# Sliding-window attention: the head sums are copied at a step's end and turned a step later, GpSimd forms the input of the third norm's root, and first chunks are masked by an addition

## The chip, the cores and the metric

The kernel runs on one core of a Trainium2 chip. Its engines, as the profile names them, are TensorE (PE, with its weight loads as PEld), VectorE (DVE), ScalarE (ACT), GpSimd (POOL) and SyncE (SP, which issues most DMAs). Each engine runs its own list of instructions in order; semaphores make one wait for another. The metric is the device time of one execution in microseconds.

## The reference

Two blocks of a small transformer on 4096 tokens of 128 channels. The change lies in one part of the second block, attention with 16 heads of 8 channels, chunks of 128 queries, each of which sees a window of 128 keys out of its own chunk and the one before:

```python
def sliding_attn(x, Wqkv, Wo):
    ...
    kk = jnp.concatenate([kp, kc], axis=3)   # previous chunk's keys (zeros for the first), own chunk's
    vv = jnp.concatenate([vp, vc], axis=3)
    scores = jnp.einsum('bhcqd,bhckd->bhcqk', qc, kk) / np.sqrt(Wd_)
    mask = (kidx <= W + j) & (kidx >= j + 1) & ((kidx >= W) | (cidx > 0))
    scores = jnp.where(mask[None, None], scores, jnp.finfo(scores.dtype).min)
    attn = jax.nn.softmax(scores, axis=-1)
    out = jnp.einsum('bhcqk,bhckd->bhcqd', attn, vv)
    return linear(out, Wo)
...
x = x + sliding_attn(rmsnorm(x, w_rms_attn), Wqkv, Wo)
x = x + glu_ffn(rmsnorm(x, w_rms_ffn), Wgate, Wup, Wout)
```

`rmsnorm` divides by the root of the mean square plus 1e-6; the one ahead of `glu_ffn` is the "third norm" here (x3 in the code). The tokens form two sequences of 2048 in the kernel, so that 2 of the 32 chunks are first chunks, with no chunk before them.

## The kernel before

The program is written out by hand for each engine. Attention works on 32 chunks; a chunk has four units of four heads, so there are N = 128 units. In the loop over steps j, step j brings in units 2j and 2j+1; a unit passes the engines in turn, each stage in the step that the loop's numbers give it:

- `scores` (PE, L857) multiplies queries by keys into one of two pairs of PSUM banks.
- `softmax_input` (DVE) copies the previous chunk's scores over the own chunk's where the mask says so (L1747, a predicated copy; for a first chunk the tile NGT, filled with -1e30, takes the place of the previous scores) and takes the negative row maximum (L1751).
- `exps` (ACT, L1210, four instructions) forms the exponentials; `weights_turn` (PE, L867) transposes them, `turned` (ACT, L1221) copies them out of PSUM, and GpSimd multiplies them by a mask (L579).
- `weighted` (PE, L883, L885, L886) multiplies them by the values, into PSUM bank 6, which holds the weighted values and the sums of a whole chunk, four units.

Once per chunk the sums are finished: `sums_copied` (ACT, L1203) copies bank 6 into the tile OT, `sums_turn` (PE, L895) transposes OT into bank 7, `heads_out` (DVE, L1760 and L1762) divides by the sums, `heads_turn` (PE, L900) transposes the heads, `turned_heads` (DVE, L1738) copies them, `out_proj` (PE, L904) multiplies by Wo, `residual` (DVE, L1767) adds the result to x, and `x3_statistics` (DVE, L1772, L1774) takes the moments for the third norm. After every eighth chunk `root_input` (DVE, L1309, L1311, L1313) forms the mean square plus epsilon of a quarter of the tokens, and GpSimd's `root` (L468) takes its power of -0.5.

There is one bank 6, so a chunk's first `weighted` waits until the chunk before has been copied out of it:

```python
def weighted(i):
    ...
    if hq == 0 and c >= 1:
        pe.wait_ge(ot_copied, c)
```

For chunk c the last `weighted` stands in step 2c+4 and the copy in step 2c+5; the first `weighted` of chunk c+1 stands in step 2c+5 too. Of the steps, the odd ones up to 67 hold a copy of sums. The feed-forward stage (`ff_turn`, `gate_up`, L919 and L920) follows; its first pieces stand among the last steps.

Of the kernel before, what the change touches and what calls it, by code (L numbers as in the profile page):

```python
# [5 lines left out]
P = 128  # L6
# [4 lines left out]
ALU = mybir.AluOpType  # L11
# [72 lines left out]
def build(nc, x, mat0, mat1, mat2, cols, rows, w2s, bqk, b1s, moe_w1, moe_w2, moe_b2, ids, out):  # L84
# [19 lines left out]
    with ExitStack() as ctx:  # L104
        def sb(name, shape, dt=F32):
            return ctx.enter_context(nc.sbuf_tensor(name, shape, dt))
# [174 lines left out]
        aoT = [BIG[:, o + P * i:o + P * i + P] for i in range(2)]  # L281
        assert o + 2 * P <= 4 * NTOK
        ot_copied, o_turned, zero_bank = sem("ot_copied"), sem("o_turned"), sem("zero_bank")
        NGT_t = sb("NGT", [P, HQ * P])
        NGT = NGT_t[:, :].rearrange("p (h k) -> p h k", h=HQ)
        PSQ = [PS[:, 2 * r:2 * r + 2, :].rearrange("p b (h k) -> p (b h) k", h=2) for r in range(2)]
        zero_col = cst[:, 4:5]
        BLT, G2 = sb("BLT", [P, E]), sb("G2", [P, NT, E])
        NM = sb("NM", [P, 2, HQ])
        RC = sb("RC", [P, NH])  # L290
        q_in, k_in = [sem(f"q_in{i}") for i in range(RP)], [sem(f"k_in{i}") for i in range(RP)]
        s_ready, d_ready, p_ready = sem("s_ready"), sem("d_ready"), sem("p_ready")
# [54 lines left out]

        N = NT * NQ

        STEPS = N // 2 + 5  # L350


        EARLY_ROWS = 40
# [104 lines left out]
        def _(pool):  # L458
# [3 lines left out]
            def root(of, q):  # L462
                sl = slice(0, 1) if of == "slots" else quarter(q)
                pool.wait_ge(var_ready, root_no(of, q))
                if of == "x1n":
                    nc.gpsimd.tensor_tensor(RS2[:, sl], VE2[:, sl], MH[:, sl], ALU.pow).then_inc(rs2_ready, 1)
                dst = RS1 if of in ("x", "x1") else RS
                nc.gpsimd.tensor_tensor(dst[:, sl], VE[:, sl], MH[:, sl], ALU.pow).then_inc(rstd_ready, 1)  # L468

            nc.gpsimd.memset(XT[:, :, 0:1], 0.0).then_inc(fills, 1)  # L470
            nc.gpsimd.memset(XN[:, :, C:C + 1], 1.0).then_inc(fills, 1)
            nc.gpsimd.memset(VN[:, :, :, DH:DHP], 1.0).then_inc(fills, 1)
# [129 lines left out]
        def _(pe):  # L602
# [321 lines left out]
            for j in range(STEPS):  # L924
                for i in units_at(2 * j):
                    scores(i)
                if chunk_at(j, 6) is not None:
                    heads_turn(chunk_at(j, 6))
                for i in units_at(2 * j - 3, 2 * j - 2):
                    weights_turn(i)  # L930
                if chunk_at(j, 5) is not None:
                    sums_turn(chunk_at(j, 5))
                if chunk_at(j, 6) is not None:
                    out_proj(chunk_at(j, 6))
                for i in units_at(2 * j + 1):
                    scores(i)
                for i in units_at(2 * j - 6, 2 * j - 5):
                    weighted(i)
                if j == N // 2 + 2:
                    pe.wait_ge(p_ready, N)  # L940
                    pe.wait_ge(pts_ready, N)
                    ff_turn(0)
                if j == N // 2 + 3:
                    gate_up(0, range(2))
# [47 lines left out]
        def _(act):  # L992
# [244 lines left out]

            for j in range(STEPS):
                for i in units_at(2 * j - 1):
                    exps(i)  # L1240
                if chunk_at(j, 5) is not None:
                    sums_copied(chunk_at(j, 5))
                for i in units_at(2 * j - 3):
                    turned(i)
                for i in units_at(2 * j):
                    exps(i)
                for i in units_at(2 * j - 2):
                    turned(i)
                if j == N // 2 + 1:
                    scale_x3(0)  # L1250
                if j == N // 2 + 3:
                    ff_turned(0)
                    scale_x3(1)
# [29 lines left out]
        def _(dve):  # L1283
# [89 lines left out]
            def constants():  # L1373
                dve.wait_ge(ld_small, 16 * 6)
                dve.wait_ge(act_pre, 3)
                st(V.tensor_scalar(col_t[:, 0:1], col_t[:, 4:5], 0.5, 0.5, ALU.mult, ALU.add))
                st(V.tensor_scalar(cst[:, 0:1], co["bg"], 0.5, None, ALU.mult))
                st(V.tensor_scalar(cst[:, 1:2], co["bd"], 0.5, None, ALU.mult))
                st(V.memset(NGT_t[:, :], NEG))
                dve.wait_ge(ld_m0, 16)  # L1380
                st(V.tensor_reduce(col_t[:, 5:6], m0["slotT"], AX_X, ALU.add))
                st.wait()
                st(V.tensor_scalar(col_t[:, 6:7], col_t[:, 2:3], 0.1, None, ALU.add))
                st(V.tensor_copy(DEC[:, :], col_t[:, 0:1].broadcast_to([P, GW])))
                V.tensor_scalar(col_t[:, 3:4], col_t[:, 5:6], 1.0 / SLOTS, None, ALU.mult).then_inc(col_ready, 2)
                st.wait()
                st(V.reciprocal(col_t[:, 7:8], col_t[:, 6:7]))
                st.wait()
                st(V.tensor_scalar(ro["b2"], ro["b2"], col_t[:, 7:8], None, ALU.mult))
                V.tensor_scalar(W2S[:, :], W2S[:, :], col_t[0:64, 7:8], None, ALU.mult).then_inc(col_ready, 1)  # L1390
                dve.wait_ge(pre_mm, 1)
                V.tensor_tensor(B1S[:, :], B1S[:, :], bank[2][0:64, 0:1], ALU.add).then_inc(pre_ready, 1)
                dve.wait_ge(fills, 3)

            st(V.memset(cst[:, 4:5], 0.0))
            st(V.memset(cst[:, 13:14], 0.5))
# [124 lines left out]
            V.tensor_tensor(sn_t, z_t, n_t, ALU.add).then_inc(slot_dve, 1)  # L1521

            dve.wait_ge(ld_m2, 16)
            V.tensor_scalar(BLR[:, :], m2["router"], co["rln_s"], None, ALU.mult).then_inc(col_ready, 1)
            gvd_weights = M2[:, p2["Wg"][0]:p2["Wd"][1]]
            V.tensor_scalar(gvd_weights, gvd_weights, co["w_mix"], None, ALU.mult).then_inc(col_ready, 1)
# [213 lines left out]
            def softmax_input(i, turned=None):  # L1740
# [3 lines left out]
                if i >= 2:  # L1744
                    dve.wait_ge(p_ready, i - 1)
                prev, cur = PSQ[r][:, :, 0:P], PSQ[r][:, :, P:2 * P]
                st(V.copy_predicated(cur, maskp, NGT if first else prev))  # L1747
                if turned is not None:
                    turned_heads(turned)
                st.wait()  # L1750
# [18 lines left out]
            def x3_statistics(c):  # L1769

                dve.wait_ge(x3_done, c + 1)
                st(V.bn_stats(ST[:, c, :], XN[:, c, 0:C]))  # L1772
                st.wait()
                st(V.bn_aggr(MV[:, c, :], ST[:, c, :]))  # L1774
                if c % QT == QT - 1:
                    st.wait()
                    q = c // QT
                    root_input("x3", q, quarter(q), None, RMS_EPS)

            V.memset(bank[6][:, :], 0.0).then_inc(zero_bank, 1)  # L1780
            for j in range(STEPS):
                for i in units_at(2 * j):
                    softmax_input(i, chunk_at(j, 6))
                if 2 * j >= N and chunk_at(j, 6) is not None:
                    turned_heads(chunk_at(j, 6))
                if chunk_at(j, 5) is not None:
                    heads_out(chunk_at(j, 5))
                if chunk_at(j, 6) is not None:
                    residual(chunk_at(j, 6))
                for i in units_at(2 * j + 1):  # L1790
                    softmax_input(i)
                if chunk_at(j, 6) is not None:
                    x3_statistics(chunk_at(j, 6))
            dve.wait_ge(x3_done, NT)
            V.memset(cst[:, 9:10], 0.0).then_inc(phase_done, 1)

# [123 lines left out]
```

## Time and profile before

| what | us |
|---|---|
| median of 3 runs (793.30 to 796.46) | 795.38 |
| the profiled execution's own time | 796.43 |
| its span in the trace | 794.6 |
| busy in it: PE | 631.4 |
| busy in it: DVE | 542.6 |
| busy in it: ACT | 464.6 |
| busy in it: POOL | 421.0 |

The span is the stretch from the first to the last instruction of the profiled execution. Engines run side by side, so their busy times overlap; a stage is bound by the chain of waits in it, not by the sum. The attention loop takes about a third of the span, from 275.4 us (its first scores) to about 532 us.

### The profile page before, as it was taken

Reading aid. Unit: us, or ns where it says so; the run is one execution under the profiler, and the core shown is the slowest. Engines: PE = TensorE matmul, PEld = TensorE weight load, DVE = VectorE, ACT = ScalarE, POOL = GpSimd, SP = SyncE. Lnnn points to the kernel's source line nnn. Section 1 sums busy time; section 2 is a strip of 40 time slices with the busy share of each in tenths; the row PEclk is TensorE's granted clock in tenths of the full one; section 3 lists DMA queues with packets and bytes.
Section 4 is the critical chain, followed back from the end, with each engine's and each line's share of the span. In section 5 each row is a group of like instructions: output and inputs, shape, how many; then the busy total and the mean of one; then the engine's idle time right before and its main releaser. Section 6 shows DMA issues by size and latency. Waiting matters only on the chain.

```text
span 794.6 us, 16707 instructions
## 1 busy us (share of the span) xinstructions
PE 631.4 (79%) x5346; PEld 451.7 (57%) x5346; DVE 542.6 (68%) x1507; ACT 464.6 (58%) x1184; POOL 421.0 (53%) x385
## 2 busy tenths in 40 slices
PE   0588866878596388989877888898999999999950
PEld 0344454755353255656555665654566699999950
DVE  6989973764976478998898889856555444434328
ACT  2533303366487489978977898974342365565530
POOL 4875100490277789988987777755000055555430
PEclk9888976577788779998999999999999999999985
DMA  8053200000034985554445860002000022222239
GB/s 284 24 119 81 54 28 0 0 1 0 11 113 144 214 190 92 93 78 59 68 76 87 111 98 2 2 2 106 1 0 1 21 70 70 73 69 69 73 90 271
DMA packets 77796, 58.53 MB, mean 74 GB/s; under 512 B 6688, under 2 KB 73760, under 8 KB 77472
## 3 DMA queue, kind: packets, MB, share of 16 engines
q1 hardware_dynamic: 73312, 48.69, 27.9%
q0 software_dynamic: 4416, 8.99, 4.0%
q8 instruction: 37, 0.61, 0.4%
q14 instruction: 31, 0.25, 0.1%
HBM read 34.82 MB, written 22.83 MB: 73 GB/s over the span
## 4 chain that ended last, share of the span: by engine, by line
PE 27%; ACT 15%; DVE 13%; issue 8%; DMA 4%; POOL 1%; DVEq 1%; SPq 0%; POOLq 0%; ACTq 0%
ACT SM L1210 8%; PE PS L979 5%; PE PS L987 5%; DVE PS L1747 4%; DMA y_by_choice<-BIG,DSTI 3%; PE PS L958 3%; DVE NM L1751 3%; PE PS L919 3%; PE PS L920 3%; ACT SM L1221 2%; PE PS L895 2%; DVE ACC L1849 2%; ACT BIG L1203 2%; DVE RC L1760 1%; PE PS L966 1%
## 5 line engine op out<-in xcount | busy, mean ns | idle before, releaser
L1210 ACT ACTIVATE SM<-PS,NM 128x128 f32<-128x128 f32 x512 | 148.6, 387 | 42.4 <-DVE NM L1751 42.3
L598 POOL DMA_INDIRECT y_by_choice<-BIG,DSTI x72 | 69.3, 962 | 149.0 <-DVE BIG L1843 137.1
L579 POOL TENSOR_TENSOR SM<-SM,M 128x512 f32<-128x512 f32 x77 | 97.8, 1275 | 24.2 <-ACT SM L1221 23.3
L468 POOL TENSOR_TENSOR RS<-VE,MH 128x8 f32<-128x8 f32 (+1 forms) x25 | 41.4, 1660 | 108.2 <-DVE VE L1318 71.7
L1280 ACT ACTIVATE BIG<-PS,CO 128x256 f32<-128x256 f32 x144 | 63.7, 474 | 54.0 <-PE PS L979 54.0
L1751 DVE TENSOR_REDUCE NM<-PS 128x4 f32<-128x512 f32 x128 | 88.1, 689 | 3.4
L1747 DVE COPY_PREDICATED PS<-M,PS 128x512 f32<-128x512 uint32 x120 | 82.5, 687 | 5.2 <-PE PS L857 3.2
L547 POOL DMA_INDIRECT x_sorted<-BIG,PJI x64 | 67.5, 1055 | 29.6 <-issue 28.7
L1221 ACT COPY SM<-PS 128x512 f32<-128x512 f32 x128 | 80.1, 627 | 0.4 <-PE PS L867 0.2
L579 POOL TENSOR_TENSOR R<-SM,M 128x512 f32<-128x512 f32 x51 | 65.6, 1292 | 15.3 <-ACT SM L1221 14.9
L867 PE MATMUL PS<-M,SM 128*128 128x128 f32 x512 | 73.0, 288 | 0.0
L987 PE MATMUL PS<-BIG 128*128 128x128 f32 x576 | 70.4, 275 | 0.1
L857 PE MATMUL PS<-BIG 48*128 48x256 bf16 (+1 forms) x512 | 51.7, 283 | 23.1 <-ACT SM L1210 11.8
L979 PE MATMUL PS<-BIG 128*128 128x256 f32 x288 | 68.2, 380 | 0.7 <-ACT BIG L1275 0.7
L987 PEld LDWEIGHTS PS<-BIG 128*128 128x128 f32 x576 | 67.1, 192 | 0.4 <-ACT BIG L1280 0.3
L867 PEld LDWEIGHTS PS<-M,SM 128*128 128x128 f32 x512 | 60.2, 148 | 8.1 <-issue 8.0
L979 PEld LDWEIGHTS PS<-BIG 128*128 128x128 f32 x288 | 52.0, 190 | 6.5 <-issue 1.0
L885 PE MATMUL PS<-SM,VN 128*9 128x128 f32 x960 | 51.8, 278 | 0.0
L1266 ACT ACTIVATE SM<-PS 128x512 f32<-128x512 f32 x32 | 19.0, 596 | 41.9 <-PE PS L920 41.9
L857 PEld LDWEIGHTS PS<-BIG 48*128 48x128 bf16 x512 | 15.0, 96 | 50.0 <-ACT SM L1210 24.3
L1813 DVE SCALAR_TENSOR_TENSOR SM<-SM,PS 128x512 f32<-128x512 f32 x32 | 22.0, 688 | 26.7 <-ACT SM L1266 26.6
L919 PE MATMUL PS<-SM,M 128*128 128x512 f32 x64 | 33.7, 608 | 6.1 <-DVE BIG L1816 6.0
(291 smaller groups left out, 1317.9 us busy)
## 6 DMA issues: line engine op xcount, KB each, us to landing
x_sorted<-SM SPq DMA_DIRECT2D x7, 715.0 KB, 6.0
BIG<-x_sorted SPq DMA_DIRECT2D x37, 130.0 KB, 2.2
BIG<-y_by_choice SPq DMA_DIRECT2D x16, 256.0 KB, 5.2
BIG<-k_parts SPq DMA_DIRECT2D x28, 144.0 KB
q_parts<-SM SPq DMA_DIRECT2D x8, 384.0 KB, 2.6
k_parts<-R SPq DMA_DIRECT2D x8, 384.0 KB, 3.2
BIG<-q_parts SPq DMA_DIRECT2D x32, 96.0 KB
BIG<-k_parts SPq DMA_DIRECT2D x32, 96.0 KB
```

The lines of the kernel that those rows point to most:

```text
L547: pool.indirect_dma_start(xs_dram, bass.IndirectOffsetOnAxis(ap=PJI[:, n // TOP, n % TOP:n % TOP + 1], axis=0), XL[:, n // TOP, :], None). ...
L579: nc.gpsimd.tensor_tensor(PC4[i % RT], PT4[i % RT], m2["maskcur"].unsqueeze(1).broadcast_to([P, HQ, P]), ALU.mult).then_inc(pc_ready, 1)
L598: pool.indirect_dma_start(y_dram, bass.IndirectOffsetOnAxis(ap=DSTI[:, t:t + 1], axis=0), YB[t], None).then_inc(y_sent[t], 16)
L857: last = mm(bank[2 * (i % 2) + a][:, b * 2 * P + lo:(b + 1) * 2 * P], QS[r][rows, hq * 2 + b, (c % 2) * P:(c % 2 + 1) * P], KS[r][rows, hq ...
L867: last = tr(bank[4 + i % 2][:, h * P:(h + 1) * P], P4[i % R3][:, h, :], ident)
L979: mm(bank[f][:, 0:BW], MW1[:, e, f * P:(f + 1) * P], XTS, start=True, stop=True).then_inc(up_ready, 1)
L987: last = mm(bank[5 + t][:, 0:P], HE[:, f, t * P:(t + 1) * P], MW2[:, e, f, :], start=(f == 0), stop=(f == NF - 1))
L1210: last = A(P4[i % R3][:, h, :], PSQ[i % 2][:, h, P:2 * P], ACT.Exp, bias=NM[:, i % 2, h:h + 1])
L1221: nc.scalar.copy(PT4[i % RT], bank4[4 + i % 2]).then_inc(pts_ready, 1)
L1280: A(HE[:, f, :], bank[f][:, 0:BW], ACT.Gelu, bias=co["b1"][:, e * NF + f:e * NF + f + 1]).then_inc(act_ready, 1)
L1747: st(V.copy_predicated(cur, maskp, NGT if first else prev))
L1751: V.tensor_reduce(NM[:, r, :], cur, AX_X, ALU.max, negate=True).then_inc(d_ready, 1)
```

## The change

Three edits. In the loops over steps, the copy of a chunk's sums stays in step 2c+5 but moves on ScalarE from behind the step's first `exps` to the step's end; everything that follows it (`sums_turn`, `heads_out`, then `heads_turn`, `turned_heads`, `out_proj`, `residual`, `x3_statistics`) moves one step later, and the loop has one step more (70 for 69). `weighted` and its waits are as they were. The three operations of the third norm's root input move from DVE to GpSimd, into `root`. The mask of a first chunk's scores becomes an addition of the tile NGM (-1e30 where the key lies outside the window, else 0) to the scores in PSUM; NGM is made once, at the second block's weights.

```diff
-        STEPS = N // 2 + 5
+        STEPS = N // 2 + 6
@@ root (GpSimd)
+                if of == "x3":
+                    m, v = MV[:, sl, 0], MV[:, sl, 1]
+                    for n, (a, b, op) in enumerate(((m, m, ALU.mult), (VE[:, sl], v, ALU.add), (VE[:, sl], EPT[:, :], ALU.add))):
+                        nc.gpsimd.tensor_tensor(VE[:, sl], a, b, op).then_inc(ms_part, 1)
+                        pool.wait_ge(ms_part, 3 * q + n + 1)
@@ TensorE's loop over steps
-                if chunk_at(j, 6) is not None:
-                    heads_turn(chunk_at(j, 6))
+                if chunk_at(j, 7) is not None:
+                    heads_turn(chunk_at(j, 7))
                 for i in units_at(2 * j - 3, 2 * j - 2):
                     weights_turn(i)
-                if chunk_at(j, 5) is not None:
-                    sums_turn(chunk_at(j, 5))
                 if chunk_at(j, 6) is not None:
-                    out_proj(chunk_at(j, 6))
+                    sums_turn(chunk_at(j, 6))
+                if chunk_at(j, 7) is not None:
+                    out_proj(chunk_at(j, 7))
                 for i in units_at(2 * j + 1):
                     scores(i)
                 for i in units_at(2 * j - 6, 2 * j - 5):
@@ ScalarE's loop over steps
                 for i in units_at(2 * j - 1):
                     exps(i)
-                if chunk_at(j, 5) is not None:
-                    sums_copied(chunk_at(j, 5))
                 for i in units_at(2 * j - 3):
                     turned(i)
                 for i in units_at(2 * j):
                     exps(i)
                 for i in units_at(2 * j - 2):
                     turned(i)
+                if chunk_at(j, 5) is not None:
+                    sums_copied(chunk_at(j, 5))
@@ softmax_input (VectorE)
-                st(V.copy_predicated(cur, maskp, NGT if first else prev))
+                if first:
+                    st(V.tensor_tensor(cur, cur, NGM[:, :].unsqueeze(1).broadcast_to([P, HQ, P]), ALU.add))
+                else:
+                    st(V.copy_predicated(cur, maskp, prev))
@@ x3_statistics (VectorE)
-                    root_input("x3", q, quarter(q), None, RMS_EPS)
+                    V.bn_aggr(MV[:, c, :], ST[:, c, :]).then_inc(var_ready, 1)
@@ VectorE's loop over steps
-                    softmax_input(i, chunk_at(j, 6))
+                    softmax_input(i, chunk_at(j, 7))
...
-                if chunk_at(j, 5) is not None:
-                    heads_out(chunk_at(j, 5))
                 if chunk_at(j, 6) is not None:
-                    residual(chunk_at(j, 6))
+                    heads_out(chunk_at(j, 6))
+                if chunk_at(j, 7) is not None:
+                    residual(chunk_at(j, 7))
```

On ScalarE, in an odd step in mid-loop, the program of before reads as follows (SM<-PS,NM are the exponentials of a unit, SM<-PS a turned unit, BIG<-PS the sums; each row ends with the semaphores that it waits for):

```order
L1210 ACTIVATE SM<-PS,NM 128x128 [waits pt_ready,d_ready]
L1210 ACTIVATE SM<-PS,NM 128x128 x3
L1203 COPY BIG<-PS 128x512 [waits o_turned,pv_ready]
L1221 COPY SM<-PS 128x512 [waits pc_ready,pv_ready,pt_ready]
L1210 ACTIVATE SM<-PS,NM 128x128 [waits pt_ready,d_ready]
L1210 ACTIVATE SM<-PS,NM 128x128 x3
L1221 COPY SM<-PS 128x512 [waits pc_ready,pv_ready,pt_ready]
```

The same odd step of the changed program, whose lines are seven further down:

```order
L1217 ACTIVATE SM<-PS,NM 128x128 [waits pt_ready,d_ready]
L1217 ACTIVATE SM<-PS,NM 128x128 x3
L1228 COPY SM<-PS 128x512 [waits pc_ready,pv_ready,pt_ready]
L1217 ACTIVATE SM<-PS,NM 128x128 [waits pt_ready,d_ready]
L1217 ACTIVATE SM<-PS,NM 128x128 x3
L1228 COPY SM<-PS 128x512 [waits pc_ready,pv_ready,pt_ready]
L1210 COPY BIG<-PS 128x512 [waits o_turned,pv_ready]
```

The copy of the sums has moved behind a turned unit, four exponentials and another turned unit.

On TensorE, an odd step of before goes like this up to the first product of a new chunk (PS<-BIG 128x256 are scores, PS<-M,SM weights being turned, PS<-M,BIG under L895 the sums being turned, PS<-SM,VN the first `weighted`):

```order
L857 MATMUL PS<-BIG 128x256 [waits p_ready]
L857 MATMUL PS<-BIG 128x256 x3
L867 MATMUL PS<-M,SM 128x128 [waits pts_ready,p_ready]
L867 MATMUL PS<-M,SM 128x128 x3
L867 MATMUL PS<-M,SM 128x128 [waits pts_ready,p_ready]
L867 MATMUL PS<-M,SM 128x128 x3
L895 MATMUL PS<-M,BIG 128x128 [waits x3_done,ot_copied]
L895 MATMUL PS<-M,BIG 128x128 x3
L857 MATMUL PS<-BIG 128x256 [waits p_ready]
L857 MATMUL PS<-BIG 128x256 x3
L885 MATMUL PS<-SM,VN 9x128 [waits vd_ready,ot_copied,pc_ready]
```

In the changed program, from the last turned weights of an odd step to the sums of the even step behind it (L911 is the output product; the products of two units are left out behind the first):

```order
L911 MATMUL PS<-M,BIG 128x128 [waits aoTs_ready]
L864 MATMUL PS<-BIG 128x256 [waits p_ready]
L864 MATMUL PS<-BIG 128x256 x3
L892 MATMUL PS<-SM,VN 9x128 [waits vd_ready,ot_copied,pc_ready]
...
L864 MATMUL PS<-BIG 128x256 [waits p_ready,k_in2,q_in2]
L864 MATMUL PS<-BIG 128x256 x3
L874 MATMUL PS<-M,SM 128x128 [waits pts_ready,p_ready]
L874 MATMUL PS<-M,SM 128x128 x3
L874 MATMUL PS<-M,SM 128x128 [waits pts_ready,p_ready]
L874 MATMUL PS<-M,SM 128x128 x3
L902 MATMUL PS<-M,BIG 128x128 [waits x3_done,ot_copied]
```

Between the wait for the copy and the turning of the sums there now stand the products of two units, one unit's scores and two units' weights; the first row that waits for the copy is a product of the next chunk.

## Rows read from the trace of the kernel before

**Rows 1.** Windows: length, busy us (instructions) of PE, PEld, DVE, ACT, POOL; clock, DMA

```profile
445.00:460.00 15.00, 13.50 (x208) 9.21 (x209) 13.24 (x29) 13.63 (x43) 11.22 (x11) 1.00 0.77 112
```

**Rows 2.** Timeline of one chunk: start, us, engine, line, op [idle, releaser]

```profile
301.25 0.60 ACT L1203 COPY BIG<-PS 128x512 f32<-128x512 f32 x1
...
301.90 0.66 PE L895 MATMUL PS<-M,BIG 128*128 128x128 f32 x4 [0.67 <-ACT BIG L1203]
...
302.49 0.39 PE L857 MATMUL PS<-BIG 48*128 48x256 bf16 x4
...
302.60 0.26 DVE L1760 RECIPROCAL RC<-PS 128x16 f32<-128x16 f32 x1 [0.67 <-PE PS L895]
...
302.81 0.42 PE L885 MATMUL PS<-SM,VN 128*9 128x128 f32 x8
...
303.10 0.69 DVE L1747 COPY_PREDICATED PS<-M,PS 128x512 f32<-128x512 uint32 x1
...
303.83 0.39 PE L857 MATMUL PS<-BIG 48*128 48x256 bf16 x4
...
304.55 1.14 ACT L1210 ACTIVATE SM<-PS,NM 128x128 f32<-128x128 f32 x4 [0.69 <-DVE NM L1751]
...
305.56 0.60 ACT L1221 COPY SM<-PS 128x512 f32<-128x512 f32 x1
...
306.03 1.19 ACT L1210 ACTIVATE SM<-PS,NM 128x128 f32<-128x128 f32 x4
...
307.59 1.09 PE L867 MATMUL PS<-M,SM 128*128 128x128 f32 x8
...
308.69 0.60 ACT L1203 COPY BIG<-PS 128x512 f32<-128x512 f32 x1
```

**Rows 3.** Timeline of ScalarE: the sums' copies, 1st, 9th, 10th, 30th of 32

```profile
293.81 0.60 ACT L1203 COPY BIG<-PS 128x512 f32<-128x512 f32 x1
...
353.31 0.60 ACT L1203 COPY BIG<-PS 128x512 f32<-128x512 f32 x1
...
364.53 0.60 ACT L1203 COPY BIG<-PS 128x512 f32<-128x512 f32 x1
...
521.23 0.60 ACT L1203 COPY BIG<-PS 128x512 f32<-128x512 f32 x1
```

**Rows 4.** Source view of the masks (ns min/median/max); timeline of a third-norm operation

```profile
L1747 DVE COPY_PREDICATED PS<-M,PS x120: 673/686/698, 282.4 to 523.1; 128x512 f32<-128x512 uint32 x120
...
L1747 DVE COPY_PREDICATED PS<-M,NGT x8: 690/956/1759, 275.9 to 405.6; 128x512 f32<-128x512 uint32 x8
...
352.71 1.56 DVE L1309 TENSOR_TENSOR VE<-MV 128x8 f32<-128x8 f32 x1
```

**Rows 5.** Timeline and windows: TensorE's longest waits and the clock beside them

```profile
282.31 1.97 PE L867 MATMUL PS<-M,SM 128*128 128x128 f32 x8
...
358.33 0.61 PE L857 MATMUL PS<-BIG 48*128 48x256 bf16 x4 [2.37 <-ACT SM L1210]
...
404.39 0.66 PE L895 MATMUL PS<-M,BIG 128*128 128x128 f32 x4 [1.86 <-ACT BIG L1203]
...
405.00:406.00 1.00, 1.00 (x27) 0.82 (x30) 0.88 (x3) 1.00 (x5) 1.00 (x1) 0.76 0.41 84
...
408.00:409.00 1.00, 1.00 (x7) 1.00 (x6) 0.96 (x3) 0.94 (x4) 0.94 (x1) 0.54 0.20 67
...
425.37 0.39 PE L857 MATMUL PS<-BIG 48*128 48x256 bf16 x4 [2.92 <-ACT SM L1210]
...
426.00:427.00 1.00, 1.00 (x8) 1.00 (x6) 1.00 (x3) 1.00 (x4) 1.00 (x1) 0.50 0.20 25
...
540.00:552.00 12.00, 10.85 (x27) 4.79 (x28) 7.50 (x12) 5.07 (x10) 10.51 (x11) 1.00 0.38 157
...
540.45 1.10 PE L919 MATMUL PS<-SM,M 128*128 128x512 f32 x2 [2.89 <-DVE BIG L1816]
```

**Rows 6.** Groups of GpSimd: its smallest two-tensor operation, busy us, mean ns

```profile
L562 POOL TENSOR_TENSOR VD<-VN 128x144 f32<-128x144 f32 x32 | 16.3, 509 | 1.5 <-PE PS L886 1.4
```

More of the change, by code:

```diff
@@ L283, in build @@
         ot_copied, o_turned, zero_bank = sem("ot_copied"), sem("o_turned"), sem("zero_bank")
-        NGT_t = sb("NGT", [P, HQ * P])
-        NGT = NGT_t[:, :].rearrange("p (h k) -> p h k", h=HQ)
+        NGM = sb("NGM", [P, P])
         PSQ = [PS[:, 2 * r:2 * r + 2, :].rearrange("p b (h k) -> p (b h) k", h=2) for r in range(2)]
@@ L289, in build @@
         NM = sb("NM", [P, 2, HQ])
+        EPT, ms_part = sb("EPT", [P, QT]), sem("ms_part")
         RC = sb("RC", [P, NH])
@@ L468, in root @@
                 nc.gpsimd.tensor_tensor(dst[:, sl], VE[:, sl], MH[:, sl], ALU.pow).then_inc(rstd_ready, 1)
+            nc.gpsimd.memset(EPT[:, :], RMS_EPS).then_inc(fills, 1)
             nc.gpsimd.memset(XT[:, :, 0:1], 0.0).then_inc(fills, 1)
@@ L1378, in constants @@
                 st(V.tensor_scalar(cst[:, 1:2], co["bd"], 0.5, None, ALU.mult))
-                st(V.memset(NGT_t[:, :], NEG))
                 dve.wait_ge(ld_m0, 16)
@@ L1392, in constants @@
                 V.tensor_tensor(B1S[:, :], B1S[:, :], bank[2][0:64, 0:1], ALU.add).then_inc(pre_ready, 1)
-                dve.wait_ge(fills, 3)
+                dve.wait_ge(fills, 4)
             st(V.memset(cst[:, 4:5], 0.0))
@@ L1523, in _ @@
             dve.wait_ge(ld_m2, 16)
+            st(V.tensor_scalar(NGM[:, :], m2["maskprev"], NEG, None, ALU.mult))
             V.tensor_scalar(BLR[:, :], m2["router"], co["rln_s"], None, ALU.mult).then_inc(col_ready, 1)
@@ L1773, in x3_statistics @@
                 st.wait()
-                st(V.bn_aggr(MV[:, c, :], ST[:, c, :]))
                 if c % QT == QT - 1:
-                    st.wait()
-                    q = c // QT
-                    root_input("x3", q, quarter(q), None, RMS_EPS)
+                    V.bn_aggr(MV[:, c, :], ST[:, c, :]).then_inc(var_ready, 1)
+                else:
+                    st(V.bn_aggr(MV[:, c, :], ST[:, c, :]))
             V.memset(bank[6][:, :], 0.0).then_inc(zero_bank, 1)
@@ L1782, in _ @@
                 for i in units_at(2 * j):
-                    softmax_input(i, chunk_at(j, 6))
-                if 2 * j >= N and chunk_at(j, 6) is not None:
-                    turned_heads(chunk_at(j, 6))
-                if chunk_at(j, 5) is not None:
-                    heads_out(chunk_at(j, 5))
+                    softmax_input(i, chunk_at(j, 7))
+                if 2 * j >= N and chunk_at(j, 7) is not None:
+                    turned_heads(chunk_at(j, 7))
                 if chunk_at(j, 6) is not None:
-                    residual(chunk_at(j, 6))
+                    heads_out(chunk_at(j, 6))
+                if chunk_at(j, 7) is not None:
+                    residual(chunk_at(j, 7))
                 for i in units_at(2 * j + 1):
                     softmax_input(i)
-                if chunk_at(j, 6) is not None:
-                    x3_statistics(chunk_at(j, 6))
+                if chunk_at(j, 7) is not None:
+                    x3_statistics(chunk_at(j, 7))
             dve.wait_ge(x3_done, NT)
```

## The prediction

> **What bounds the kernel now.** I read the chain of waits first: through the attention loop it goes in turn over ScalarE, VectorE and TensorE, with no engine that holds it for long. The windows say the same: of 15 us in mid-loop PE is busy 13.50, DVE 13.24, ACT 13.63 [rows 1]. So the loop is a ring of three nearly full engines, and what counts is the time round the ring, which the timeline of one chunk shows [rows 2]. From one copy of sums (301.25) to the next (308.69) is 7.44 us, and it is made of:
>
> - copy to turning: 301.25 to 301.90, 0.65 us, PE having waited 0.67 for it;
> - turning to the reciprocal: 302.60, 0.70 us, DVE having waited 0.67;
> - reciprocal and division: to 303.10, 0.50 us;
> - mask and maximum of the next unit: to 304.55, 1.45 us, ACT having waited 0.69;
> - ScalarE's row up to the next copy: three exps and two turned units, 4.14 us.
>
> The 0.67, 0.67 and 0.69 are the stall that the sums' copy sends round the ring in each chunk. The copies of the 1st and the 30th chunk lie 227.42 us apart, 29 intervals [rows 3]; 29 x 7.44 would be 215.8, so 11.6 us are irregular. 3.8 of them lie in the one interval of 11.22 us between the 9th and the 10th copy [rows 3], in which DVE's first operation for the third norm took 1.56 us [rows 4].
>
> **The change part by part.** The sums first. What they gain is plain: the odd step no longer stalls between the copy and the next unit's mask. What they cost is in `weighted`. Its first unit of a chunk still waits for the copy, since there is one bank 6, and it stands in the same odd step as the copy. Before, the copy came early in the step: it started at 301.25 and `weighted` at 302.81, behind other work of PE [rows 2]. Now ScalarE first does a turned unit, an exps and a turned unit more. From rows 2 an exps takes 1.01 us of ScalarE (304.55 to 305.56) and a turned unit 0.47 (305.56 to 306.03), so the copy starts 1.95 us later in the step. PE stands still at `weighted`, and queued behind it are the scores of the next step, on which DVE's masks and then ScalarE's exponentials wait. The new ring, each term from rows 2:
>
> - copy to `weighted`: 0.65;
> - `weighted` of two units: 302.81 to 303.83, 1.02;
> - scores: 302.49 to 302.81, 0.32;
> - two units of weights turned: 1.09;
> - the sums turned: 0.70; reciprocal and division 0.50; mask and maximum of the next unit 1.45, as before;
> - ScalarE up to its next copy: two exps and two turned units, 2 x (1.01 + 0.47) = 2.96.
>
> Sum: 8.69 us, against 7.44. Two things changed in the ring: 1.02 + 0.32 + 1.09 = 2.43 us of PE's work now lie between the copy and the turning, and ScalarE's part is 1.18 us shorter, since the copy stands later in it. DVE's masks of the even step's first unit run beside the turning and end before it; `turned_heads` and `residual` lie beside as well.
>
> 29 intervals of 8.69 are 252.0 us, 24.6 more than before, if the irregular 11.6 us go. At the loop's start the first copy comes 1.95 later. At its end one more step stands between, but the last copies wait for no exponentials; I take 0 there, with 1.5 to either side (the turning, division and next turning of the last chunk, 0.70 + 0.50 and some 0.3, which may land behind the first feed-forward products). That makes plus 26 us, 822.
>
> **The clock of TensorE.** PE is busy 13.50 of 15 us, 6.70 of a chunk's 7.44 [rows 1]. In a ring of 8.69 it would be idle for 1.99 us, and all of that in one place, ahead of `weighted`. Rows 5 have four waits of this size: 2.37, 1.86, 2.92 and 2.89 us. The first three stand in this loop, and the granted clock fell to 1.2 GHz at each: the scores behind the 2.37 take 0.61 us where others take 0.39 [rows 2, 5], behind the 2.92 the clock is 0.50 in the microsecond from 426, and behind the 1.86 it is 0.76 in that from 405 and 0.54 in that from 408, with about 3.4 us at the low level between. The fourth, at 540.45, stands among the big products of the feed-forward stage, and the clock stayed at 2.4 GHz (1.00 over 540 to 552). At the low level a pair of units takes 1.97 us to turn instead of 1.09, 1.8 times [rows 2, 5]. 3.4 us of that do 1.9 us of full-speed work, so a fall that covers PE's 3.1 us of the ring (1.02 + 0.32 + 1.09 + 0.70) costs 1.5 us; covering all of it, it would cost 2.5. Bounds for a chunk are thus 8.69 (no fall) and 11.2 (always low). I take a fall in three of four chunks, as in rows 5, at 1.5 us: 8.69 + 1.12 = 9.81. 29 x 9.81 = 284.5, 57.1 more than 227.4.
>
> The Trainium skill, "TensorE: Matmul & The Clock Gate", in the section on a second failure mode from cycling PSUM queues, tells of short idle times between groups of products after which the clock swings between its two levels. By that the clock would swing here too; the three waits of this loop in rows 5 agree, the fourth does not. No run here shows yet what a wait in every chunk does.
>
> **The third norm's input.** DVE loses three small operations per quarter, one of which took 1.56 us [rows 4], and with them the stalls behind; I count their share of the 11.6 us as gone. GpSimd gains three operations and three waits, four times. Its smallest operation on two tensors that rows show takes 0.51 us on 144 columns [rows 6], here are 8; so 0 to 0.51 each, at most 1.5 us per quarter. GpSimd is busy 11.22 of 15 us [rows 1] and its products are used more than a step later, so I count nothing; without that cover it would be 6 us in all. If the irregular 11.6 us stayed for another reason, they would come on top.
>
> **The first chunks' masks.** Eight predicated copies from NGT took 0.69 to 1.76 us, the other 120, whose data lie in PSUM, 0.67 to 0.70 [rows 4]. An addition of NGM to PSUM is not in the trace. It lies between 0.67, the least of the 120, and 1.76, the longest of the eight; I take 0.69, since like the 120 it has one input in PSUM. At the other end four of them in mid-loop would keep about 4 x 1.07 = 4 us. The tile's making (one small VectorE operation for one fill taken away) I take as nothing, 0.7 at most.
>
> The Trainium skill, "SBUF — State Buffer", section "Who interferes with whom", says that a VectorE instruction with two SBUF inputs contends with a GpSimd instruction that reads SBUF, and one with a single such input does not. By that rule the additions take about 0.69 us each whatever GpSimd does, and the operation that took 1.56 us was held up by its products. Rows 4 agree: only forms whose inputs all lie in SBUF are ever slow.
>
> **The rivals.**
> - *The clock holds.* PE is full for 6.7 us of each chunk, and one short wait might not lower the clock, as at 540.45. Then 822. Against it are three of the four waits of rows 5.
> - *The clock is low throughout.* Once low, PE's parts might stay so: a chunk of 11.2, 29 x 11.2 = 324.8, plus 97.4 and 2: 895. Against it, the full level came back 3.4 us after 405.5 though the loop went on.
> - *Faster.* If the copy did not come too late for `weighted`, the ring would be open and the fullest engine would set the pace: ScalarE's 13.63 of 15, 6.76 us per chunk. 29 x 6.76 = 196.0, minus 31.4, plus 2: 766. It decides when the copy has landed by the time PE comes to `weighted`. In rows 2 that is 302.81, and a copy started at 301.25 + 1.95 lands at 303.85; PE loses no work ahead of it that would give a whole microsecond, since its own 0.67 wait is gone as well.
> - *No difference.* The irregular 11.6 us and the stall saved would have to balance a late copy of which half is hidden; a ring of 7.8 would do it. No row gives that number.
>
> **How the numbers follow.** The sum is made against the profiled execution, 796.4 us, which is 1.05 above the median of the three runs. 57.1 + 1.95 = 59.0 more gives 855.4, and 854 against the median. Chances: the forecast (falls in half of the chunks or more, 843 to 865) 0.55; the clock holds, or nearly so, 0.25; low throughout 0.07; faster 0.08; little or no difference 0.05, of which 0.02 still slower by over 0.5%, which is about what a measurement of this kernel tells from no change. So slower 0.89, same 0.03, faster 0.08. The range reaches from just below the rival whose clock holds, 814, to 870, above a fall in every chunk (29 x 10.19 = 295.5, 865) with some irregular waits left; outside lie 0.08 + 0.05 + 0.07.
>
> **What would show it.** In the profile of after: copies of sums 8.7 to 10.2 us apart; PE waiting about 2 us in each chunk ahead of the first `weighted`, released by the copy; the granted clock under 1.00 in the loop; no wait of PE ahead of the turning of the sums; no long VectorE operation at the quarters and first-chunk masks of about 0.7. The prediction is wrong if the copies come closer than 7.44 us, and its size is wrong if the granted clock in the loop stays at 1.00.

## The result and the profile after

The changed kernel takes 861.80 us (median of 4 runs, 860.39 to 862.84); the kernel before takes 794.34 beside it (4 runs, 793.30 to 796.46). The ratio is 1.084, with a 95% interval of 1.0816 to 1.0865: slower by 8.4%. The profiled execution took 862.15 us, its span is 860.2.

Where the time went can be read from three places. In the span of 860.2 (794.6 before) the copies of sums are the milestones; these are the timeline's rows for the 1st to 3rd and the 29th and 30th, to set beside [rows 3]:

```profile
294.16 0.67 ACT L1210 COPY BIG<-PS 128x512 f32<-128x512 f32 x1
304.30 0.67 ACT L1210 COPY BIG<-PS 128x512 f32<-128x512 f32 x1
314.44 0.67 ACT L1210 COPY BIG<-PS 128x512 f32<-128x512 f32 x1
...
573.27 0.67 ACT L1210 COPY BIG<-PS 128x512 f32<-128x512 f32 x1
583.20 0.67 ACT L1210 COPY BIG<-PS 128x512 f32<-128x512 f32 x1
```

| stretch | before, us | after, us | difference |
|---|---|---|---|
| span's start to the 1st copy | 293.81 | 294.16 | +0.35 |
| 1st to 30th copy, 29 intervals | 227.42 | 289.04 | +61.62 |
| 30th copy to the span's end | 273.37 | 277.00 | +3.63 |

The sum is 65.6, the whole difference of the spans. Of the 29 intervals 27 lie between 9.53 and 10.15 us, 17 of these at 10.13 to 10.15; two are 8.57 and 8.54. One chunk at 10.14, by the timeline of all engines, answers to [rows 2]:

```profile
324.57 0.67 ACT L1210 COPY BIG<-PS 128x512 f32<-128x512 f32 x1
...
325.34 0.43 PE L892 MATMUL PS<-SM,VN 128*9 128x128 f32 x8 [2.09 <-POOL SM L586]
...
326.43 0.60 PE L864 MATMUL PS<-BIG 48*128 48x256 bf16 x4
...
326.96 1.97 PE L874 MATMUL PS<-M,SM 128*128 128x128 f32 x8
327.08 0.69 DVE L1757 COPY_PREDICATED PS<-M,PS 128x512 f32<-128x512 uint32 x1 [1.94 <-PE PS L864]
...
328.11 0.59 ACT L1228 COPY SM<-PS 128x512 f32<-128x512 f32 x1 [1.83 <-PE PS L874]
...
328.73 1.05 PE L902 MATMUL PS<-M,BIG 128*128 128x128 f32 x4
```

PE stands still for 2.09 us ahead of the chunk's first `weighted`, and starts 0.10 us after the copy of the sums ends (324.57 + 0.67 = 325.24). Behind it come the scores at 0.60 instead of 0.39 us, the turning of two units of weights at 1.97 instead of 1.09, and VectorE and ScalarE wait 1.94 and 1.83 us for them. The windows show the clock beside it (length; busy us of PE, PEld, DVE, ACT, POOL; granted clock; DMA):

```profile
325.00:326.00 1.00, 0.66 (x25) 0.67 (x29) 0.14 (x1) 1.00 (x5) 1.00 (x2) 1.00 0.87 232
326.00:327.00 1.00, 1.00 (x21) 0.31 (x11) 0.00 (x0) 0.29 (x2) 0.57 (x1) 0.62 0.78 91
327.00:328.00 1.00, 1.00 (x7) 1.00 (x6) 0.89 (x2) 0.00 (x0) 0.00 (x0) 0.50 1.02 102
328.00:329.00 1.00, 1.00 (x7) 1.00 (x6) 0.50 (x1) 0.89 (x3) 0.22 (x1) 0.50 0.92 112
329.00:330.00 1.00, 1.00 (x8) 0.49 (x6) 0.18 (x1) 1.00 (x4) 1.00 (x1) 0.68 0.87 120
330.00:331.00 1.00, 1.00 (x34) 0.78 (x32) 0.96 (x3) 0.22 (x1) 0.05 (x1) 1.00 0.84 115
...
445.00:460.00 15.00, 12.61 (x155) 8.98 (x152) 9.60 (x20) 9.75 (x31) 11.05 (x12) 0.77 0.55 94
```

About one microsecond after PE resumed, the clock falls to 1.2 GHz (0.50) and is back at 2.4 GHz (1.00) from 330: some 3.4 us at the low level. Beside [rows 1], DVE's busy time in the same 15 us drops from 13.24 to 9.60 and ACT's from 13.63 to 9.75; PE's falls less, to 12.61, with 155 instructions for 208, since part of its work runs at half speed. PE's waits from 294 to 584 us, by what ended them (us in all, times, longest):

```profile
PE PS L892 <- POOL SM L586: 33.3, 16, 2.1
PE PS L892 <- POOL R L586: 18.9, 9, 2.2
PE PS L892 <- issue: 8.3, 4, 2.1
PE PS L890 <- POOL R L586: 2.1, 1, 2.1
```

That is 30 waits, 62.6 us, all ahead of a chunk's first `weighted`, and none ahead of the sums' turning any more. The releaser that the profile names is a product of GpSimd, or none at all; PE waits there for a product of GpSimd and for the copy, and the row shows the one that it takes for the last. The count of GpSimd's products speaks against it. The wait that ends at 325.34 is for the first unit of the fifth chunk, and GpSimd makes one product for each of a chunk's four units, in order, so that it needs the 17th:

```profile
315.62 1.28 POOL L586 TENSOR_TENSOR SM<-SM,M 128x512 f32<-128x512 f32 x1
```

It ended at 316.90, 8.4 us before PE moved. Experiment 3 tests it.

### The profile page after: what moved, and what is told of

It reads as the page before. It is cut to its first block, busy times and chain, and to the rows that moved or that the text cites. A ratio compares the mean times of both kernels' runs of the same rounds, so it can differ in the third digit from the quotient of the medians.

```text
span 860.2 us, 16704 instructions
## 1 busy us (share of the span) xinstructions
PE 663.2 (77%) x5346; PEld 481.0 (56%) x5346; DVE 532.6 (62%) x1495; ACT 464.5 (54%) x1184; POOL 421.9 (49%) x398
## 4 chain that ended last, share of the span: by engine, by line
PE 51%; DVE 13%; POOL 12%; issue 12%; ACT 5%; DMA 4%; SPq 1%; DVEq 1%; POOLq 0%; ACTq 0%
PE PS L874 6%; PE PS L994 6%; PE PS L986 6%; POOL SM L586 5%; PE PS L892 4%; PE PS L893 4%; PE PS L864 3%; PE PS L965 3%; POOL R L586 3%; PE PS L926 3%; PE PS L756 3%; PE PS L927 2%; DMA y_by_choice<-BIG,DSTI 2%; PE PS L902 2%; PE PS L658 2%
## 5 line engine op out<-in xcount | busy, mean ns | idle before, releaser
L1228 ACT COPY SM<-PS 128x512 f32<-128x512 f32 x128 | 78.0, 610 | 58.7 <-PE PS L874 58.7
L892 PE MATMUL PS<-SM,VN 128*9 128x128 f32 x960 | 55.4, 290 | 61.3 <-POOL SM L586 34.1
L874 PE MATMUL PS<-M,SM 128*128 128x128 f32 x512 | 92.9, 341 | 0.0
L874 PEld LDWEIGHTS PS<-M,SM 128*128 128x128 f32 x512 | 76.8, 178 | 12.2 <-issue 11.8
L986 PE MATMUL PS<-BIG 128*128 128x256 f32 x288 | 68.2, 380 | 0.7 <-ACT BIG L1282 0.7
L864 PE MATMUL PS<-BIG 48*128 48x256 bf16 (+1 forms) x512 | 56.6, 306 | 14.1 <-DVE PS L1789 9.2
L892 PEld LDWEIGHTS PS<-SM,VN 128*9 128x9 f32 x960 | 24.0, 91 | 77.1 <-POOL SM L586 39.2
L986 PEld LDWEIGHTS PS<-BIG 128*128 128x128 f32 x288 | 52.0, 190 | 6.5 <-issue 1.0
```

The source lines that it names most:

```text
L864: last = mm(bank[2 * (i % 2) + a][:, b * 2 * P + lo:(b + 1) * 2 * P], QS[r][rows, hq * 2 + b, (c % 2) * P:(c % 2 + 1) * P], KS[r][rows, hq ...
L874: last = tr(bank[4 + i % 2][:, h * P:(h + 1) * P], P4[i % R3][:, h, :], ident)
L892: mm(dst, VN[:, c - 1, hh, :], PT4[i % RT][:, h, :], start=True, stop=False)
L986: mm(bank[f][:, 0:BW], MW1[:, e, f * P:(f + 1) * P], XTS, start=True, stop=True).then_inc(up_ready, 1)
L1228: nc.scalar.copy(PT4[i % RT], bank4[4 + i % 2]).then_inc(pts_ready, 1)
```

## The experiments

The theory after the result: the copy, now at the step's end, comes too late for `weighted`, which has only one bank; the wait closes a ring of 8.57 us, and since PE stands still once a chunk its clock falls and adds 1.57. The rivals: GpSimd holds PE (it is named as the releaser, and has the root's three operations on top); the wait is harmless and the clock alone, or the clock harmless and the wait alone, makes the time. In the diffs, "-" is the kernel named and "+" the experiment; "..." marks what is left out.

**1. The root's input and the added masks alone.** Against the changed kernel, the move of the sums is undone, the copy's place, the turning and all that follows it:

```diff
+                if chunk_at(j, 5) is not None:
+                    sums_turn(chunk_at(j, 5))
                 if chunk_at(j, 6) is not None:
-                    sums_turn(chunk_at(j, 6))
...
                 for i in units_at(2 * j - 1):
                     exps(i)
+                if chunk_at(j, 5) is not None:
+                    sums_copied(chunk_at(j, 5))
...
                     turned(i)
-                if chunk_at(j, 5) is not None:
-                    sums_copied(chunk_at(j, 5))
...
```

> Only the third norm's input on GpSimd and the added mask; the sums are copied and turned where they were before. Theory (those two edits take the irregular waits away, the move of the copy costs all the rest): 29 even intervals of 7.44 us and about 783 us, 11 under before. Rival (the irregular waits come from elsewhere, GpSimd's new operations cost as much as VectorE's): 794 us, the intervals around the quarters still 8 to 11 us.

Measured: 784.68 us (782.68 to 788.09), ratio 0.986 (0.9814 to 0.9907). Its 29 intervals lie between 7.33 and 7.46 us but for one of 7.94, 216.1 together for 227.4 before: 11.3 of the 11.6 irregular us are gone. So these two edits gain by themselves, and the loss is the move's.

**2. The move of the sums alone.** Against the kernel before, the first edit of the change and nothing else:

```diff
-        STEPS = N // 2 + 5
+        STEPS = N // 2 + 6
...
-                if chunk_at(j, 5) is not None:
-                    sums_copied(chunk_at(j, 5))
                 for i in units_at(2 * j - 3):
...
                 for i in units_at(2 * j - 2):
                     turned(i)
+                if chunk_at(j, 5) is not None:
+                    sums_copied(chunk_at(j, 5))
...
```

> Only the move: copy at the step's end, turning and what follows a step later; root input and masks as before. Theory: a ring of 10.1 us per chunk as in the changed kernel, and since VectorE idles some 2 us in each such chunk the old root input is partly hidden: 862 to 868 us. Rival (irregular waits add in full): 873 us. Rival (the move is not what costs): near 794 us.

Measured: 861.82 us (859.80 to 864.31), ratio 1.0837 (1.0785 to 1.0889), the same as the whole change. Alone the two other edits gain 10 us; beside the move they gain nothing that these times show. VectorE's slow third-norm operations are still there, the longest of 1.90 us at 374.87, but VectorE now waits for PE in the chunks, 2.10 us at 366.80 and 1.90 at 386.88; the operation takes the place of such a wait, and its interval is 10.14 like those beside it. Not all is hidden: behind the slow masks (428 to 434) one interval is 10.90, and the clock held in four chunks here, in two in the changed kernel, so that some 3 us of gain can hide in the level times. GpSimd's three new root operations cannot be the cause of the loss: this kernel has none of them.

**3. The copy back behind the first exps, the turning still a step later.** Against the changed kernel:

```diff
                 for i in units_at(2 * j - 1):
                     exps(i)
+                if chunk_at(j, 5) is not None:
+                    sums_copied(chunk_at(j, 5))
                 for i in units_at(2 * j - 3):
                     turned(i)
...
                     turned(i)
-                if chunk_at(j, 5) is not None:
-                    sums_copied(chunk_at(j, 5))
```

> The changed kernel with the copy of the sums back behind the step's first exponentials; the turning and all that follows stay a step later. Theory (the first product of a chunk waits for the copy): that wait is gone, and the turning has half a step of time, so chunks of 6.8 to 7.2 us, bound by the fullest engine, about 770 us. Rival (the product waits for GpSimd's masked weights, which the profile of the changed kernel names as what ended the wait): chunks stay at 10.1 us, 860 us. Rival (the turning a step later costs by itself): between 794 and 860.

Measured: 777.08 us (775.85 to 781.94), ratio 0.9768 (0.9725 to 0.9811). It beats both kernels, and it is 7.6 us shorter than experiment 1 (784.68): the turning a step later gains, once the copy stays early. The intervals are 7.04 to 7.14 but for three. Windows of mid-loop, and PE's waits from 295 to 502 us:

```profile
445.00:460.00 15.00, 13.91 (x212) 9.69 (x212) 14.01 (x30) 14.18 (x46) 11.59 (x11) 1.00 0.75 108
```

```profile
PE PS L864 <- ACT SM L1217: 11.2, 25, 0.8
PE PS L892 <- POOL R L586: 2.1, 2, 1.3
PE PS L892 <- POOL SM L586: 0.7, 3, 0.3
```

Of the 62.6 us ahead of `weighted` about 3 are left, though GpSimd's products and root operations are those of the changed kernel, in the same order. So it was the copy that PE waited for, and the releaser that the profile named was the wrong one. What is left is PE waiting about 0.45 us for ScalarE's exponentials at the scores.

**4. Filler products into the wait.** To tell the wait from the clock: in the changed kernel PE gets five products per chunk ahead of the first `weighted`, which write columns of bank 7 that are idle then (nothing reads the result):

```diff
+                if j <= N // 2 and chunk_at(j, 7) is not None:
+                    pe.wait_ge(x3_done, chunk_at(j, 7) + 1)
+                    for _ in range(5):
+                        mm(bank[7][:, P:4 * P], ident, M0[:, 0:3 * P], start=True, stop=True)
                 for i in units_at(2 * j - 6, 2 * j - 5):
                     weighted(i)
```

> The changed kernel with five 128x128x384 products into idle columns of bank 7 in each chunk, put on TensorE where it waits for the copy; their result is not read. Theory (the wait costs twice, by itself and by the clock that falls behind it): the granted clock stays at 1.00 in the loop, chunks of 8.7 us, 820 to 825 us. Rival (the fall of the clock is a mark of the wait and costs nothing of its own): chunks of 10.1 us, 860 us or more.

Measured: 865.13 us (861.24 to 868.76), ratio 1.0864 (1.0813 to 1.0916): a miss, and by itself it does not decide. PE's timeline shows why:

```profile
335.87 3.49 PE L947 MATMUL PS<-M 128*128 128x384 f32 x10
339.29 0.43 PE L892 MATMUL PS<-SM,VN 128*9 128x128 f32 x8
```

The fillers last to 339.29, while this chunk's copy had landed at 337.81 (337.14 + 0.67). They fill the wait and run 1.5 us over it. The clock stays at 0.99 from 300 to 520, and the ring is 9.96: I had gained the clock and spent as much on the fillers.

**5. Two filler products.** The same with `range(2)`:

```diff
-                    for _ in range(5):
+                    for _ in range(2):
```

> As the run with filler products, but two per chunk instead of five: five took 3.42 us, 1.4 us more than the wait that they were to fill, two take 1.4 us and leave some 0.6 us of it. Their result is not read. Theory (the wait costs 1.25 us by itself and 1.45 by the clock that falls behind it): granted clock 1.00 in the loop, chunks of 8.7 us, 820 us. Rival (the ring is 10 us long whatever the clock does, as the five products may suggest): 860 us.

Measured: 822.62 us (821.29 to 824.12), ratio 1.0348 (1.0320 to 1.0376). One chunk of PE, from its timeline, and the windows of the loop:

```profile
336.27 1.56 PE L947 MATMUL PS<-M 128*128 128x384 f32 x4
338.31 0.43 PE L892 MATMUL PS<-SM,VN 128*9 128x128 f32 x8 [0.48 <-issue]
338.52 0.43 PE L893 MATMUL PS<-SM,VD 128*9 128x128 f32 x8
...
339.32 0.39 PE L864 MATMUL PS<-BIG 48*128 48x256 bf16 x4
339.65 1.09 PE L874 MATMUL PS<-M,SM 128*128 128x128 f32 x8
340.57 0.60 PE L902 MATMUL PS<-M,BIG 128*128 128x128 f32 x4
```

```profile
300.00:520.00 220.00, 205.27 (x2705) 134.58 (x2706) 170.93 (x360) 176.38 (x541) 170.45 (x162) 1.00 0.45 67
```

PE does more work than in the changed kernel and the kernel is 39 us shorter. The clock is 1.00 from 300 to 520, the turning of weights is back at 1.09 us, and 28 of the 29 intervals are at most 8.58, the value of the changed kernel's two short ones. The first, 9.95, stands behind the one wait that no filler fills (2.13 us, up to 294.01), and there the clock is 0.68 over the next 5 us. With the clock up the late copy thus costs 27.0 us against the kernel before (822.62 against 795.61 beside it), net of what the other two edits gain, and 45.5 against experiment 3; the clock's fall costs another 40 (861.80 against 794.34 is 67.5). Both halves of the theory are needed.

**6. The copy in the middle of the step.** Against the changed kernel, behind the first turned unit:

```diff
                 for i in units_at(2 * j - 3):
                     turned(i)
+                if chunk_at(j, 5) is not None:
+                    sums_copied(chunk_at(j, 5))
                 for i in units_at(2 * j):
                     exps(i)
                 for i in units_at(2 * j - 2):
                     turned(i)
-                if chunk_at(j, 5) is not None:
-                    sums_copied(chunk_at(j, 5))
```

> The changed kernel with the copy one place later than in the early one: behind the first turned unit of the odd step. Theory (a ring through copy, products, scores, turning, division, mask and ScalarE's row up to the copy): 4.71 + 0.50 + 1.45... summed as 5.73 us up to ScalarE plus one exponential and one turned unit, 1.48, makes 7.21 us per chunk against 7.09 of the early copy, 778 to 782 us, clock at 1.00. Rival (any copy behind other work is as bad as the last place): 820 us or more.

Measured: 778.80 us (776.08 to 779.56), ratio 0.9794 (0.9771 to 0.9817); intervals of 7.04 to 7.19 but for two. A copy one turned unit later costs nothing that the intervals show, though PE now waits again ahead of `weighted`, about 0.6 us in each chunk, in place of its wait at the scores.

**7. The copy behind the second exps**, one turned unit ahead of where the change has it:

```diff
                 for i in units_at(2 * j):
                     exps(i)
+                if chunk_at(j, 5) is not None:
+                    sums_copied(chunk_at(j, 5))
                 for i in units_at(2 * j - 2):
                     turned(i)
-                if chunk_at(j, 5) is not None:
-                    sums_copied(chunk_at(j, 5))
```

> The copy one place ahead of the changed kernel's: behind the second exponentials, before the last turned unit. Theory (the same ring): 5.73 plus two exponentials and one turned unit, 2.49, makes 8.22 us per chunk at full clock: about 807 us if the clock holds, 849 if it falls in each chunk by 1.45 us; TensorE's wait is 1.5 us, between the 0.7 that never lowered the clock and the 2.1 that did in nearly every chunk, so either. Rival (a copy ahead of the last turned unit frees the ring): below 795.

Measured: 827.08 us (825.12 to 828.66), ratio 1.0389 (1.0361 to 1.0418), between the two values expected. PE waits about 1.6 us in each chunk, and the granted clock falls after some of these waits and not after others. Two neighbouring chunks of PE's timeline, and the windows of both:

```profile
314.59 0.43 PE L892 MATMUL PS<-SM,VN 128*9 128x128 f32 x8 [1.61 <-POOL SM L586]
...
315.93 1.97 PE L874 MATMUL PS<-M,SM 128*128 128x128 f32 x8
...
324.03 0.43 PE L892 MATMUL PS<-SM,VN 128*9 128x128 f32 x8 [1.56 <-issue]
...
325.37 1.09 PE L874 MATMUL PS<-M,SM 128*128 128x128 f32 x8
```

```profile
313.80:323.50 9.70, 7.88 (x103) 5.77 (x103) 6.97 (x15) 7.04 (x23) 6.90 (x8) 0.82 0.04 11
323.50:331.60 8.10, 6.48 (x103) 4.59 (x103) 6.71 (x15) 6.88 (x22) 6.76 (x7) 1.00 0.85 132
```

Of the 29 intervals 15 are at most 8.28 us (most 8.09 or 8.10) and 14 between 9.43 and 9.67. The point from which a later copy costs time lies between the places of experiments 6 and 7, one exps apart.

**8. The root's input alone**, against the kernel before; GpSimd's side is that of the change:

```diff
...
-                st(V.bn_aggr(MV[:, c, :], ST[:, c, :]))
                 if c % QT == QT - 1:
-                    st.wait()
-                    q = c // QT
-                    root_input("x3", q, quarter(q), None, RMS_EPS)
+                    V.bn_aggr(MV[:, c, :], ST[:, c, :]).then_inc(var_ready, 1)
+                else:
+                    st(V.bn_aggr(MV[:, c, :], ST[:, c, :]))
```

> The kernel before with the third norm's root input on GpSimd and nothing else. Theory (most of the irregular 11.6 us are the quarters' stalls): 8.5 us less than before, 786 us, and the added mask is worth the 1 to 3 us that separate it from the run with both edits, 784.7. Rival (the mask gives most of it): above 790.

Measured: 789.53 us (789.25 to 790.90), ratio 0.9931 (0.9907 to 0.9956). By the intervals 8.3 of the irregular us go with the root's input (219.1 for 227.4) and 3.0 more with the masks (216.1 in experiment 1), as the theory has it; by the times it is 6.1, short of the 8.5 expected, and 4.2 (10.2 in experiment 1 less 6.1). The four masks from NGT in mid-loop take 1.06 to 2.10 us here, 1.52 on average.

## Why the prediction came out as it did

**The ring.** The mechanism is the one forecast: the copy misses `weighted`, the scores queue behind it, and PE's wait moves there from the turning; only the sign that the profile would name the copy as the releaser did not come. Forecast 8.69 us, measured 8.57 (the two short intervals, and experiment 5). Taking experiment 5's chunk apart from its copy at 337.54: to `weighted` 0.77 (forecast 0.65: PE needs 0.10 after the copy's end), `weighted` 1.01 (1.02), scores 0.33 (0.32), weights 0.92 (1.09), and the rest up to the next copy at 346.11 5.54 (5.61). The term that was too large is the weights': 1.09 is the time of the group to its modelled end, but the next product starts 0.92 after it. One takes starts from starts in such a sum.

**The clock.** What a fall costs was right: 10.14 - 8.57 = 1.57 us, forecast 1.5, with the forecast 3.4 us at the low level. In the chunk shown it is 0.08 at `weighted`, 0.20 at the scores, 0.85 at the weights and 0.44 at the turning and what waits for it. The step that failed in size is "a fall in three of four chunks": it fell in 27 of 29. I had drawn the share from four waits of which three were followed by a fall; waits that repeat in each chunk were followed by one nearly each time. In us: forecast 29 x 1.12 = 32.5, measured 289.04 - 29 x 8.57 = 40.5. Four waits were too few, and two of them came out the other way in experiment 8: the 1.86 us one (there at 399.84) left the clock at 1.00, and the 2.89 us one, the exception in rows 5, was followed by a fall. The Trainium skill, "TensorE: Matmul & The Clock Gate", section on a second failure mode from cycling PSUM queues, has the clock swing in a loop that keeps pausing briefly. This trace agrees: the clock falls and comes back in 27 of 29 chunks, most of them 10.1 us long, and holds in two, of 8.57 and 8.54.

**The irregular 11.6 us.** Counted as gone, and gone: no interval is longer than the 10.15 of a chunk with a fall. But here they were hardly a gain of the other two edits, as I wrote it: experiment 2 has the long VectorE operations still in it and takes the same time. The edits gain 10 us in the ring of before (experiment 1), where VectorE has no such idle time.

**The prices.** The added masks were right:

```profile
L1755 DVE TENSOR_TENSOR PS<-PS,NGM x8: 689/699/700, 274.3 to 432.6; 128x512 f32<-128x512 f32 x8
```

The forecast was 0.69. The Trainium skill, "SBUF — State Buffer", section "Who interferes with whom", says that a VectorE instruction with one SBUF input, outside its two-port modes, does not contend with GpSimd. This trace agrees: none of the eight, each with one input in PSUM, takes more than 0.70. GpSimd's three operations, bounded by 0 and 0.51 us, take 0.20 each, with all four quarters 2.4 us:

```profile
L469 POOL TENSOR_TENSOR VE<-VE,MV 128x8 f32<-128x8 f32 x4 | 0.8, 200 | 0.3
```

**Start and end.** From the loop's first mask to the first copy it is 19.83 us for 17.94, +1.89 where 1.95 was forecast. The mask itself came 1.5 us earlier in this execution, 274.33 for 275.87; over the ten profiled executions it lies between 272.8 and 277.1, and at 274.09 in experiment 2, whose program up to there is that of before, so this is scatter. The end was forecast at 0 with 1.5 to either side and cost 3.63: outside. The feed-forward products start 0.85 us sooner after the 30th copy than before, but the last chunk's heads are now turned behind the first of them:

```profile
596.24 1.02 PE L927 MATMUL PS<-SM,M 128*128 128x512 f32 x2
597.10 0.60 PE L902 MATMUL PS<-M,BIG 128*128 128x128 f32 x4
598.38 0.33 PE L907 MATMUL PS<-M,BIG 128*128 128x128 f32 x1 [0.68 <-DVE BIG L1772]
599.09 0.49 PE L911 MATMUL PS<-M,BIG 128*128 128x128 f32 x2 [0.38 <-DVE BIG L1745]
599.42 0.60 PE L614 MATMUL PS<-M,BIG 128*128 128x128 f32 x4
602.90 2.04 PE L926 MATMUL PS<-SM,M 128*128 128x512 f32 x2 [2.89 <-DVE BIG L1825]
604.74 1.72 PE L927 MATMUL PS<-SM,M 128*128 128x512 f32 x2
606.29 1.02 PE L926 MATMUL PS<-SM,M 128*128 128x512 f32 x2
```

From the first feed-forward product (593.56) to the one behind the 2.89 us wait it is 9.34 us, before 8.01; that the sums' chain might land there stood in the forecast. With the 0.85 it makes +0.48, inside the forecast's 1.5. What did not stand there is the clock: the product pairs at 602.90 and 604.74 take 3.39 us to the next start, before 1.79, +1.60. It cannot be put down to the move: in experiments 1 and 8, which lack it, the feed-forward products come in the order of before, again 8.01 us up to the same wait, and the clock fell there too; the kernel before is the only one of the ten whose clock held:

```profile
526.15 2.05 PE L925 MATMUL PS<-SM,M 128*128 128x512 f32 x2 [2.89 <-DVE BIG L1824]
531.01 1.63 PE L926 MATMUL PS<-SM,M 128*128 128x512 f32 x2 [2.89 <-DVE BIG L1822]
```

A further +1.74 lies in the last stage of the program, behind the feed-forward stage, from its first product of L979 (L986 after; 630.61 and 694.47) to the span's end: 163.99 us before and 165.73 after. No edit touches that stage, and it takes 163.99 to 169.52 in the ten profiled executions, least in the kernel before. From 606.29 to 694.47, against 542.24 to 630.61 before, it is -0.19. So most of the 3.63 is scatter between executions and not the move's price.

**The sum.** Forecast +57.1 + 1.95 + 0; measured +61.6 + 0.35 + 3.6. Two misses of the same sign, the share of falls (8.0 us) and the end (3.6), less what the ring (29 x 0.12, 3.5) and the start (1.6) came out shorter, make the 6.6 us by which the spans' difference (65.6) exceeds the forecast 59.0. That the time lies so near the forecast is luck in part: the short ring and start hid 5 us of the two misses.

**The rivals.** The clock that holds was priced at 822; experiment 5 made that case, with two filler products in each chunk, and took 822.62. The closeness is partly luck, since its 29 intervals are 2.5 us shorter than the forecast 252.0 and its end 3.3 longer than before. A clock that is low throughout did not come: the full level was back some 3.4 us after each fall. For the faster case the point from which it decides was put at PE's coming to `weighted`; experiments 3, 6 and 7 bear that out: a copy ahead of the step's second exps opens the ring, one behind it does not. Its price was too low: 777 where 766 stood, for the ring is then 7.1 us and not ScalarE's busy 6.76, as PE still waits for ScalarE at the scores.

## What to carry to other kernels

When a step is moved, look at who needs its result in the old place: the turning of the sums had time for another step, the buffer behind the copy had not, and the same change with the copy left where it was gains 2.3% instead of losing 8.4%. A new wait of PE in each round of a loop is priced twice, with the clock up and with it down, and how often it falls is better tried than guessed: here after 27 of 29 waits of 2.1 us and 14 of 29 of 1.6 us. What an edit gains alone (10 us here) may be worth nothing beside another that opens idle time on the same engine.

## What the runs showed of the hardware

- Equal waits are not followed by equal clocks. In experiment 7 waits of about 1.6 us recur in each chunk, and the granted clock falls in 14 of 29. In the changed kernel waits of 2.1 us recur every 10.14 us and a fall follows 27 of 29; the one of 2.01 us at 365.45 is not followed by one (the weights behind it take 1.09 us, and the clock is 1.00 from 365 to 373.3). With waits of about 0.5 (experiment 5) it falls in none of the chunks from 300 to 520. The wait of 2.89 us in the feed-forward stage left the clock at 1.00 in the kernel before [rows 5]; in the nine other kernels the mean clock of the 5 us behind it is 0.50 to 0.68, and in two of these, experiments 1 and 8, the products ahead of it come in the same order at the same spacing. What decides was not settled.
- Work that nobody needs can shorten a kernel: two products of 128x384, 1.56 us per chunk in PE's idle time, kept the clock up and took 39 us off (experiment 5); five of them, 3.49 us, ran past the idle time and gained nothing (experiment 4).
- A profile's releaser can be the wrong one of two: 26 of the 30 waits ahead of `weighted` were put down to GpSimd; the product needed at 325.34 had ended 8.4 us before, and moving ScalarE's copy removed the waits.
